# Storing the third tree's rows in sorted order and gathering them in the attention

### What does this kernel compute?

```python
def _fff(x, nw, nb, w1, b1, w2, b2, act):
    node = jnp.zeros(x.shape[:2], dtype=jnp.int32)
    for _ in range(DEPTH):                      # DEPTH = 8
        logit = jnp.einsum('bsd,bsd->bs', x, nw[node]) + nb[node]
        node = 2 * node + 1 + (logit > 0).astype(jnp.int32)
    leaf = node - NN
    h = act(jnp.einsum('bsd,bsdl->bsl', x, w1[leaf]) + b1[leaf])
    return jnp.einsum('bsl,bsld->bsd', h, w2[leaf]) + b2[leaf]

q = _fff(xn, q_nw, q_nb, q_w1, q_b1, q_w2, q_b2, relu)
k = _fff(xn, k_nw, k_nb, k_w1, k_b1, k_w2, k_b2, relu)
v = _fff(xn, v_nw, v_nb, v_w1, v_b1, v_w2, v_b2, relu)
att = jax.nn.softmax(jnp.einsum('bqd,bkd->bqk', q, k) / jnp.sqrt(jnp.float32(D)), axis=-1)
y = xn + jnp.einsum('bqk,bkd->bqd', att, v)
return y + _fff(y, f_nw, f_nb, f_w1, f_b1, f_w2, f_b2, gelu)
```

### Which lines change?

The third tree's `acc` is no longer scattered onto its biases. SyncE stores it in sorted order to `sorted2`, two tiles to a DMA. The seats of the third tree are kept (`seats2`) and loaded by the attention. There, for each batch, the biases are loaded as the values, and GpSimd gathers the tree's rows onto them by four indirect DMAs that add; it does this one period ahead, before the paths of the period. Trees 0 and 1 are scattered as before, and the fourth tree only has its array renamed. TensorE's product with the values waits for the gathers.

```diff
@@ -1115,6 +1115,7 @@
         self.decays_sync(e, 0)
         self.walk(e, iter(()), self.project_sync, self.invert_sync, self.state_sync, self.routes.steps_sync(e))
         e.wait_ge(self.og_out, 16 * self.CALLS)
+        e.wait_ge(self.routes.xT_in, self.routes.SEATS_OUT)
         for j in range(2):
             e.wait_ge(self.routes.bias_out[j], 16 * len(self.routes.trees) * TILES // 2)
         e.sem_inc(self.g.over, 1)
...
@@ -1164,6 +1165,7 @@
 
     RT, V, SORT, PLACED = 8, 24, 43, 31
     ROUNDS = TILES // RT
+    SEATS_OUT = 16 * 3 * ROUNDS + 16
     LEAD, RANKING, SEATING = 8, 28, 2 * (N_BATCH + 1)
 
     def __init__(self, g, trees, rows_in, cols_in, banks, before=None):
...
@@ -1245,6 +1247,8 @@
         for _ in range(self.RANKING):
             yield
         e.wait_ge(self.sorting, self.SORT * F + self.PLACED)
+        if F == self.trees[-1]:
+            e.dma_start(self.g.dram["seats2"], self.posi[:]).then_inc(self.xT_in, 16)
         for c in range(N_BATCH):
             self.wait_buffer(e, 8 * F + c)
             e.dma_start(self.xr[c % 2][:, :, 0:DIM], rows(self.g.dram[self.rows_in], c)).then_inc(self.staged[c % 2], 16)
...
@@ -1781,7 +1785,7 @@
     def __init__(self, g, trees, act, routes, before=None):
 
         self.g, self.trees, self.act, self.home = g, trees, act, before is None
-        self.bias_in, self.biased = routes.bias_in, 16 * len(routes.trees) * TILES // 2
+        self.bias_in, self.biased = routes.bias_in, 16 * len(routes.trees) * TILES // 2 + 64 * 4
         self.n = g.stage()
         own, U = g.scoped(), self.U
         sb = lambda n, shape, dt=F32: own(f"q{trees[0]}_{n}", shape, dt)
...
@@ -1803,7 +1807,8 @@
             self.xs_in, self.w_in, self.unsorted = before.xs_in, before.w_in, before.unsorted
             self.turned, self.column0, self.column1, self.numbered, self.copied = before.turned, before.column0, before.column1, before.numbered, before.copied
             self.hidden, self.activated, self.masked, self.output, self.added, self.cleared = before.hidden, before.activated, before.masked, before.output, before.added, before.cleared
-            self.leaves_in, self.rows_out = routes.tree_in, (g.stored[2][1], g.stored[3][1])
+            self.leaves_in = routes.tree_in
+        self.rows_out, self.stored = (g.stored[2][1], g.stored[3][1]), (64, 0) if self.home else (192, 128)
 
     def at_segments(self, e, Q, what):
 
...
@@ -1923,14 +1928,10 @@
             b = (n - self.ROWS_FROM) // 4
             if F < last and (n - self.ROWS_FROM) % 4 == 0 and 0 <= b < N_BATCH:
                 self.load_rows(e, F + 1, b)
-        if self.home:
-            for j in range(4):
-                e.wait_ge(self.unsorted[j], 128 * (last + 1))
-        else:
-            for t in range(0, TILES, 2):
-                self.store_sorted(e, last, t)
-            for j in range(2):
-                e.wait_ge(self.rows_out[j], (4 * 16, 0)[j] + 128)
+        for t in range(0, TILES, 2):
+            self.store_sorted(e, last, t)
+        for j in range(2):
+            e.wait_ge(self.rows_out[j], self.stored[j] + 128)
         e.sem_inc(self.g.over, 1)
 
     def tensor(self, e):
...
@@ -2046,7 +2047,7 @@
     def store_sorted(self, e, F, t):
 
         e.wait_ge(self.added, SEGS * F + t + 1 + GROUPS)
-        e.dma_start(self.g.dram[f"tree{F}"][ds(t * P, 2 * P), :].rearrange("(t p) d -> p t d", p=P), self.acc[:, t * DIM:(t + 2) * DIM].rearrange("p (t d) -> p t d", t=2)).then_inc(self.rows_out[t // 2 % 2], 16)
+        e.dma_start(self.g.dram[f"sorted{F}"][ds(t * P, 2 * P), :].rearrange("(t p) d -> p t d", p=P), self.acc[:, t * DIM:(t + 2) * DIM].rearrange("p (t d) -> p t d", t=2)).then_inc(self.rows_out[t // 2 % 2], 16)
 
     def add_biases(self, e):
 
...
@@ -2062,14 +2063,11 @@
         first, last = self.trees[0], self.trees[-1]
         e.wait_ge(self.g.over, 5 * self.n)
         if self.home:
-            for Q in range(SEGS * first, SEGS * last + self.SCATTER + TILES):
-                f, due = (Q - self.SCATTER) // SEGS, (Q - self.SCATTER) % SEGS
-                if f < last:
-                    due = due // 3 * 2 + due % 3 if due % 3 < 2 else TILES
-                if f >= first and due < TILES:
-                    self.scatter(e, f, due)
+            for F in range(first, last):
+                for t in range(TILES):
+                    self.scatter(e, F, t)
             for j in range(4):
-                e.wait_ge(self.unsorted[j], 128 * (last + 1))
+                e.wait_ge(self.unsorted[j], 128 * last)
         else:
             self.add_biases(e)
         e.sem_inc(self.g.over, 1)
...
@@ -2082,6 +2080,7 @@
     T0, V0, S0 = Norms.T * 4, Norms.V * 4, Norms.S * 4
     L0 = (4 * 16, 0, 0, 0)
     T, V, S = 18, 23, 7
+    B0 = 16 * 3 * TILES // 2
 
     def __init__(self, g, before):
         self.g = g
...
@@ -2092,7 +2091,7 @@
         self.qT, self.kT, self.yT = (two(n, [P, KC, SEQ]) for n in ("qT", "kT", "yT"))
         self.pr = [two(f"pr{j}", [P, SEQ]) for j in range(TPB)]
         self.pT = [two(f"pT{j}", [P, TPB, P]) for j in range(TPB)]
-        self.st = two("st", [P, TPB, 4])
+        self.st, self.seats = two("st", [P, TPB, 4]), own("seats", [P, TILES], I32)
         self.routes = RoutesOfAttention(g, 3, before)
 
     def sync_side(self, e, s, i):
...
@@ -2113,6 +2112,7 @@
     def sync(self, e):
         g = self.g
         e.wait_ge(g.over, 5 * self.n)
+        e.dma_start(self.seats[:], g.dram["seats2"]).then_inc(self.routes.xT_in, 16)
         for i in range(N_BATCH // 2):
             finish(self.sync_side(e, 0, i), self.sync_side(e, 1, i))
             if i == 0:
...
@@ -2151,7 +2151,7 @@
             ins.then_inc(me, 1)
         for t in range(TPB):
             yield
-            e.wait_ge(g.loaded[2][s], self.L0[2] + 16 * (i + 1))
+            e.wait_ge(self.routes.bias_in[s], self.B0 + 64 * (i + 1))
             e.wait_ge(g.on_vector[s], v0 + 11 + 2 * t)
             for k in range(TPB):
                 ins = e.matmul(bk[t][:, 0:DIM], self.pT[t][s][:, k, :], self.v[s][:, k, :], start=(k == 0), stop=(k == 3))
...
@@ -2255,9 +2255,22 @@
             e.wait_ge(g.on_scalar[s], self.S0 + 4 * self.S)
         e.sem_inc(g.over, 1)
 
+    def add_tree(self, e, i):
+
+        g = self.g
+        for s in range(2):
+            e.wait_ge(g.loaded[2][s], self.L0[2] + 16 * (i + 1))
+            for t in range(TPB):
+                u = TPB * (2 * i + s) + t
+                e.indirect_dma_start(self.v[s][:, t, :], None, g.dram["sorted2"], bass.IndirectOffsetOnAxis(self.seats[:, u:u + 1].bitcast(U32), 0), compute_op=ALU.add).then_inc(self.routes.bias_in[s], 16)
+
     def gpsimd(self, e):
         e.wait_ge(self.g.over, 5 * self.n)
+        e.wait_ge(self.routes.xT_in, self.routes.SEATS_OUT + 16)
+        self.add_tree(e, 0)
         for i in range(N_BATCH // 2):
+            if i + 1 < N_BATCH // 2:
+                self.add_tree(e, i + 1)
             self.routes.paths_gpsimd(e, i)
         e.wait_ge(self.routes.walked, 1 + self.routes.WALK * N_BATCH // 2)
         e.sem_inc(self.g.over, 1)
```

More of the change, by code:

```diff
@@ L1775 @@
     U, LOADS, LAG = 16, 9, 2
-    COPIES, SCATTER, CLEAR, AHEAD = 6, 35, 43, 3
+    COPIES, CLEAR, AHEAD = 6, 43, 3
     ROWS_FROM, COLUMNS_FROM, WEIGHTS_FROM = 31, 36, 34
@@ L2311 @@
     NL, NR, NV, NS = Outputs.L0[0:2], Outputs.R0[0:2], 14, 2
-    ADDED0 = 3 * 128
+    ADDED0 = 2 * 128
     def __init__(self, g, segments):
@@ L2463, in norm_gpsimd @@
         for t in range(TPB):
-            e.indirect_dma_start(z[:, t, :], None, g.dram["tree3"], bass.IndirectOffsetOnAxis(self.seats[:, TPB * b + t:TPB * b + t + 1].bitcast(U32), 0), compute_op=ALU.add).then_inc(self.added[b % 2], 16)
+            e.indirect_dma_start(z[:, t, :], None, g.dram["sorted3"], bass.IndirectOffsetOnAxis(self.seats[:, TPB * b + t:TPB * b + t + 1].bitcast(U32), 0), compute_op=ALU.add).then_inc(self.added[b % 2], 16)
         for _ in range(5):
@@ L3187 @@
 SCRATCH = {"xf": ((TOKENS, DIM), F32), "xnT": ((KC, P, TOKENS), F32), "xfT": ((KC, P, TOKENS), F32), "ab": ((N_BATCH, P, 64), F32), "kinds": ((2, P, KINDS, TILES, 4), F32), "sums": ((TILES * HEADS, P), F32), "og": ((TOKENS, 512), F32),
- "z": ((TOKENS, DIM), F32), "seats": ((P, TILES), I32), "leaves": ((P, TILES), I32), "x1": ((TOKENS, DIM), F32), "xn2": ((TOKENS, DIM), F32), "xn2T": ((KC, P, TOKENS), F32)}
-SCRATCH |= {f"xs{F}": ((TOKENS, ROW), F32) for F in range(4)} | {f"tree{F}": ((TOKENS, DIM), F32) for F in range(4)}
+ "z": ((TOKENS, DIM), F32), "seats": ((P, TILES), I32), "seats2": ((P, TILES), I32), "sorted2": ((TOKENS, DIM), F32), "sorted3": ((TOKENS, DIM), F32), "leaves": ((P, TILES), I32), "x1": ((TOKENS, DIM), F32), "xn2": ((TOKENS, DIM), F32), "xn2T": ((KC, P, TOKENS), F32)}
+SCRATCH |= {f"xs{F}": ((TOKENS, ROW), F32) for F in range(4)} | {f"tree{F}": ((TOKENS, DIM), F32) for F in range(3)}
 def build(nc, shapes, out_shapes):
```

### Where does the old version spend its time?

How to read it: one execution, slowest core, us unless ns; L and a number is a source line. 1 busy time by engine, 2 the same in 40 slices (tenths; PEclk the granted TensorE clock), 3 DMA queues, 4 the chain that set the end, 5 groups by cost and what they waited for, 6 DMA issues and landing times.

```text
span 3691.7 us, 86961 instructions
## 1 busy us (share of the span) xinstructions
PE 3180.7 (86%) x35506; PEld 2221.4 (60%) x35518; DVE 2186.1 (59%) x4814; ACT 1428.5 (39%) x3328; POOL 931.6 (25%) x845
## 2 busy tenths in 40 slices
PE   5689988888898889888868859775989999999998
PEld 5367666666766666666757747564445545555553
DVE  6566787666687676677356625545345545545444
ACT  1534543443444444344145512134342433433341
POOL 0112221412222321222316633331212212230110
PEclk6898998899997888998589979898889999999999
DMA  6111211302111311211258653285111111111000
GB/s 235 41 36 45 64 50 39 116 27 64 59 51 57 98 36 38 61 51 55 75 187 220 129 129 120 68 274 174 35 41 47 35 35 46 47 35 41 1 18 17
DMA packets 220727, 276.66 MB, mean 75 GB/s; under 512 B 35248, under 2 KB 169136, under 8 KB 219952
## 3 DMA queue, kind: packets, MB, share of 16 engines
q1 hardware_dynamic: 181920, 215.37, 18.1%
q0 software_dynamic: 34064, 51.54, 6.7%
q10 hardware_dynamic: 4352, 4.20, 0.4%
HBM read 180.43 MB, written 90.60 MB: 73 GB/s over the span
## 4 chain that ended last, share of the span: by engine, by line
PE 66%; DVE 16%; ACT 5%; issue 4%; DMA 3%; POOL 2%; another core or an unknown queue 0%; DVEq 0%; ACTq 0%; SPq 0%; POOLq 0%
PE banks L3020 6%; PE banks L570 5%; DVE s_d_kq L663 4%; PE banks L2588 2%; PE banks L1955 2%; PE banks L2572 2%; PE banks L1274 2%; PE banks L806 2%; PE banks L1964 2%; PE banks L2600 2%; PE banks L966 2%; PE banks L2740 2%; PE banks L2830 2%; PE banks L794 2%; PE banks L964 2%
## 5 line engine op out<-in xcount | busy, mean ns | idle before, releaser
L570 PE MATMUL banks<-s_d_xT,s_w_qkvg 128*128 128x512 f32 x640 | 349.6, 674 | 15.3 <-DVE s_d_kq L663 11.2
L663 DVE SCALAR_TENSOR_TENSOR s_d_kq<-banks,s_conv_w,s_d_kq 128x511 f32<-128x511 f32 (+2 forms) x384 | 285.9, 745 | 52.7 <-ACT s_d_kq L615 43.1
L2702 ACT ACTIVATE s_g_pT<-banks 128x1536 f32<-128x1536 f32 (+1 forms) x96 | 152.8, 1591 | 357.2 <-PE banks L2590 357.2
L2666 DVE TENSOR_REDUCE s_g_nmax<-banks 128x4 f32<-128x512 f32 (+3 forms) x128 | 187.9, 1489 | 161.6 <-PE banks L2574 161.6
L3020 PE MATMUL banks<-s_m_we,s_m_tT 128*128 128x512 f32 x512 | 232.2, 598 | 7.7 <-DVE s_m_x L3084 7.4
L570 PEld LDWEIGHTS banks<-s_d_xT,s_w_qkvg 128*128 128x128 f32 x640 | 128.3, 212 | 118.4 <-issue 92.2
L641 ACT ACTIVATE s_d_square<-banks 128x128 bf16<-128x128 f32 x512 | 134.0, 275 | 160.0 <-PE banks L599 160.0
L615 ACT ACTIVATE s_d_kq<-banks,s_conv_w 128x512 f32<-128x512 f32 x128 | 87.8, 686 | 276.0 <-PE banks L570 275.4
L1955 PE MATMUL banks<-s_q_xsT,s_q_w 128*128 x1008 | 158.3, 280 | 39.0 <-issue 30.4
L1955 PEld LDWEIGHTS banks<-s_q_xsT,s_q_w 128*128 128x128 f32 x1008 | 152.0, 194 | 61.4 <-issue 49.7
L2044 POOL DMA_INDIRECT tree<-s_q_acc,s_q_toki x96 | 151.1, 1574 | 140.8 <-DVE s_q_acc L2024 116.2
(11 more groups left out here) (399 smaller groups left out, 7507.6 us busy)
## 6 DMA issues: line engine op xcount, KB each, us to landing
s_q_w<-w12p SPq DMA_DIRECT2D x128, 257.0 KB, 6.2
s_q_xs<-xs SPq DMA_DIRECT2D x32, 516.0 KB
s_d_E<-sums SPq DMA_DIRECT2D x64, 256.0 KB, 3.5
s_r_xT<-xfT SPq DMA_DIRECT2D x12, 1024.0 KB, 6.9
tree<-s_r_bias SPq DMA_DIRECT2D x96, 128.0 KB
s_r_work<-xf SPq DMA_DIRECT2D x24, 512.0 KB, 4.2
og<-s_d_o SPq DMA_DIRECT2D x16, 512.0 KB
s_o_og<-og SPq DMA_DIRECT2D x16, 512.0 KB, 4.7
```

Of the source, the lines that this page charges most:

```text
L570: ins = e.matmul(bk[6 + j % 2][:], w[:, par, c, self.COL[what] + h * P:self.COL[what] + (h + 1) * P], xT[:, c, :], start=(c == 0), stop=(c ...
L663: e.scalar_tensor_tensor(d[:, a:], bk[6 + j % 2][:, 0:SEQ - a], cw[:, par, k0 + 3 - a:k0 + 4 - a], d[:, a:], ALU.mult, ALU.add).then_inc(s ...
L2666: e.tensor_reduce(self.nmax[:, t, :].rearrange("p (k d) -> p k d", k=4)[:, :, 16], psum[:, 0:4, a:a + (t + 1) * P], AX.X, ALU.max, negate= ...
L2702: e.activation(self.pT[c][:], psum[:, 0:4, 0:self.COLUMNS[c]], ACT.Exp).then_inc(self.exped, 1)
```

### How fast was the old version?

| | |
|---|---|
| profiled execution | 3693.41 us |
| its span | 3691.7 us |
| PE busy | 3180.7 us (86%) |
| DVE busy | 2186.1 us (59%) |
| ACT busy | 1428.5 us (39%) |
| POOL busy | 931.6 us (25%) |
| `tree<-s_q_acc` indirect DMAs on POOL (96) | 151.1 us busy |
| the three trees' scatters, first to last start | 1926.6 to 2147.8 us |

### Did it help?

The kernel now needs 1.1% less time.

The changed kernel took 3657.74 us (median of 4 runs, 3653.71 to 3658.38); beside them the kernel before took 3701.28 us (median of 4, 3692.35 to 3706.68). The ratio is 0.9892, 95% interval 0.9871 to 0.9913: faster by 1.1%. The time lies 4.3 us under the forecast range. The ratios of the experiments leave out two executions that ran slow as a whole: one of 4622.7 us (granted clock 0.622) with the new arrays alone, and one of 3747.34 us with every gather made twice.

The account below looks back on a forecast made before the run. The prediction took the kernel, where the change acts, to be bound by the handoff out of the tree stage: 30.7 us gained, less about 0.4 us for the seats, net 30, so 3703.77 - 30 = 3674 us, range 3662 to 3690.

Parts of the forecast that it names:

- The handoff: End of the third tree to the attention's first load: removing 32 scatters cuts 32.9 us to 2.2, gaining 30.7 us.
- The gathers: On GpSimd inside the attention: 32 gathers land before the products with values need them, so they cost no time.
- the path steps behind the gathers: Tree-path steps on GpSimd start some 8 us later; VectorE's later use was reckoned to have that slack, counted as nothing.
- The forecast's slower case: Attention: late values or slow gathers stall the start and three periods by 8 to 9 us, near 3708 us; no separate chance.
- The seats' load: Ahead of the attention's first query, key and value loads: one more issue, costing about 0.4 us.
- The rest of the kernel: Everything outside the counted terms: taken over unchanged within the base time of 3703.77 us.

### Why the gain was foreseen and the time still fell outside the range

The main cause of the result is the handoff out of the tree stage. Before, the attention's first load left 32.9 us after VectorE's last addition, because GpSimd was still issuing the third tree's scatters, one every 1.86 us; after, it left 2.2 us after. With the scatters put back and the gathers, which they make needless, taken out, the kernel took 3697.47 us, a ratio of 0.9993 to the kernel before, and the handoff was 30.8 us again. With only the gathers taken out the changed kernel stayed fast (3666.97 us), so it is the scatters that cost.

**The handoff (forecast 32.9 - 2.2 = 30.7 us): right.** It measured 32.86 - 2.23 = 30.6 us. The forecast took the 2.2 us from the end of the fourth tree, where the same kernel already stored plainly; the third tree's handoff came out the same. Issuing each store as its tiles are finished is a part of it: with all stores after the last addition the handoff was 13.8 us.

The Trainium skill, page "DMA: Bandwidth & Descriptors", section "SWDGE vs HWDGE vs iDMA", says that a DMA that adds as it moves can only be issued by GpSimd, where software computes the descriptors, while those of SyncE are made by hardware, which it calls the faster setup. The traces agree: 1.56 us of GpSimd for a scatter of 128 rows, 0.36 us of SyncE for a store of 256 rows.

**The gathers (forecast: hidden, no stall): right.** From the first product with values to the last logits it took 153.6 us without any gathers and 153.6 us with them. The forecast had the second period's gathers end 2215 - 2198.1 = 16.9 us after the first period's products; they ended 17.6 us after them. The room is small: with every gather made twice the attention grew by 52.8 us, and with the path steps ahead of the gathers on GpSimd by 39.1 us and the whole gain was gone (3705.51 us). For the path steps behind the gathers the forecast assumed slack without working it out, and there luck helped: they ended 47.0 us after the period's first product instead of 38.8, and VectorE's sum waited 0.75 us for them, a wait that did not reach TensorE. The forecast's slower case, a stall of 8 to 9 us at the start and in each of three periods, some 34 us, did not occur. Turning GpSimd's order around cost about as much, but otherwise: 13 us in each of three periods and none at the start.

**The seats' load (forecast 0.4 us): right.** The first query load follows it by 0.38 us.

**The rest of the kernel, taken over unchanged from the base of 3703.77 us, and the range (3662 to 3690 us) around it: this step failed.** The mis-sized term is the first layer, for which the sum had neither a change nor a spread. With the 1803.7 us that the changed kernel's profile took from the tree stage to the end, and 1.7 us between a span and its timed run, 3674 us asks for a tree stage that begins at 3674 - 1.7 - 1803.7 = 1868.6 us. In the result's profile (3658.0 us timed) it began at 1852.6, and these 16 us are the whole miss of that execution; in a second profile of the same program it began at 1868.6.

The base itself was good to 2 us: 106 executions of the kernel before have a mean of 3701.5. But I gave the result some 12 us to the fast side without asking how far single executions of this kernel lie apart. They ran from 3673.3 to 3726.5 us, and 17 of the changed kernel from 3650.6 to 3676.2. The four runs of the result lay low among those: the next thirteen had medians of 3665.16 (seven) and 3665.59 us (six), inside the range, if 8 to 9 us under its middle. So the miss was for the larger part the luck of four executions. A spread of 14 us stood already in the three runs given before the change.

Where the spread lies can be seen by taking it away. The tree stage began between 1848.4 and 1877.3 us in fourteen profiles, 13.7 us apart in two profiles of the kernel before and 16.0 us apart in two of the changed kernel. The span less that beginning is steady:

| program | span less the beginning of the tree stage, us |
|---|---|
| before, first and second profile | 1831.1, 1834.5 |
| before, with the new arrays only | 1834.2 |
| changed, three profiles | 1803.7, 1800.9, 1800.7 |

The means are 1833.3 and 1801.8, a gain of 31.5 us, against the 30 that were forecast. The first layer's length goes with the clock that TensorE was granted: in the three profiles in which it was shortest (1848.4 to 1852.6 us) the mean granted clock there was 0.88 of full speed, in the three in which it was longest (1873.6 to 1877.3 us) 0.86. The whole time does too: over 102 executions of the kernel before, the fastest quarter had a mean of 3685.9 us at a granted clock of 0.912, the slowest quarter 3716.3 us at 0.904 (means over stretches at its two levels, 2.4 and 1.2 GHz). That is a correlation, not an experiment.

**What stays open.** The means of all timed runs differ by 3701.5 - 3663.3 = 38.2 us, with standard errors of 1.1 and 1.6 us, and the traces locate 31.5. The new places of the arrays show no sign of making up the other 6.7 us (ratio 0.9998 with them alone), but the interval from 0.9971 does not exclude it. With the scatters put back and the gathers out, 24 runs have a mean of 3699.5 us, 36.2 above the changed kernel, and there the traces locate as much: 1837.8 us from the tree stage to the end in the mean of two profiles, against 1801.8, with 28.6 us at the handoff and the rest in pieces of 2 to 4 us in the tree stage, before the first product and behind the attention. That kernel is thus 4.5 us slower than the kernel before from the tree stage on, and yet not slower as a whole. The 6.7 us would therefore lie ahead of the tree stage, which began at 1866.5 us in the mean of the five profiles with all scatters and at 1863.2 in the nine without; the spread does not let one call that a difference. Whether a few us of the first layer are a gain of the change or luck is not settled.

### What carries over to other kernels?

At a barrier between stages, look for the engine that is last and ask whether its work must be done there: GpSimd's 60 us of scatters became as many us of gathers, and 31 us were gained because the new place has idle time on that engine. Such a move pays only while the work fits: put it on the queue ahead of what can wait, and work out from the trace when it must have landed; here it was worth 39 us that the gathers stood ahead of the path steps on GpSimd and not behind them. And before giving a range, look at how far executions of the same program lie apart, and compare stretches of the traces rather than spans when that spread is a third of the gain.

### What had not been expected of the hardware

- Between executions of one program the first 1.86 ms varied by up to 16 us, while the 154 us of the attention, in which TensorE waited for no one, repeated to 0.2 us in every profile in which its products did not wait for the gathers. TensorE's mean granted clock was 0.86 to 0.88 of full speed in the one stretch; in the other it was 1.00, which is 2.4 GHz, in the profiles of the kernel before and of the changed kernel.
- The stretch from the handoff to the first product, in which eight loads of 512 KB run at once, took 32.4 to 35.4 us in programs that issue the same eight loads in the same order. The load that TensorE waits for landed 7.62 us after its issue in the second profile of the changed kernel and 10.88 us in the kernel with its scatters back.
